# Routed expert units of two sizes, 512 and 256 rows, in a macaron block with a mixture of experts

## What was changed

A routed unit has 512 or 256 rows. Per layer there are 15 full and 9 half units, in a fixed order: three half ones, then three full and one half by turns, and two half ones last. The tables now give each expert full units and, for a rest of at most 256 rows, a half one; full units beyond 15 go to pairs of half ones. Everything of a unit but its weights is cut to its size. The loops of two units are written out, the rows of padding behind each expert's region are 256 in place of 512, and the tables take more VectorE operations.

```diff
-ROUTED_UNITS = (TOP * TOKENS + EXPERTS * (UNIT - 1)) // UNIT
+HALF = UNIT // 2
+HALVES = (TOP * TOKENS + EXPERTS * (HALF - 1)) // HALF
+HALF_UNITS = EXPERTS + 1
+FULL_UNITS = (HALVES - HALF_UNITS) // 2
+ROUTED_UNITS = FULL_UNITS + HALF_UNITS
...
+def slots():
+    left = [("half", 6), ("half", 5), ("half", 4)]
+    rest = [3, 2, 1, 0]
+    for n in range(FULL_UNITS):
+        left.append(("full", FULL_UNITS - 1 - n))
+        if n % 3 == 2 and rest:
+            left.append(("half", rest.pop(0)))
+    left += [("half", 7), ("half", 8)]
+    return left
+SLOTS = slots()
+SLOT_TILES = [UNIT // P if kind == "full" else HALF // P for kind, _ in SLOTS]
...
 def unit_tables(self, dve, chain):
-        chain.then(dve.tensor_tensor(over[:, :, :], count_of[:, :].unsqueeze(2).to_broadcast([P, EXPERTS, EXPERTS]),
-                                     steps.unsqueeze(1).to_broadcast([P, EXPERTS, EXPERTS]), ALU.is_gt))
-        chain.then(dve.tensor_reduce(units_of[:, :], over[:, :, :], AX.X, ALU.add))
...
+        for l in range(2):
+            last = dve.tensor_reduce(units_of[:, l, :], over[:, :, l, :], AX.X, ALU.add)
+        chain.then(last)
+        chain.then(dve.tensor_tensor(units_of[:, 1, :], units_of[:, 1, :], units_of[:, 0, :], ALU.subtract))
...
-def run_steps(eng, step):
-    a = BLOCKS + 4
-    d = a + (UNITS - 1 - a) // 2 * 2
-    for u in range(a):
-        step(u, u)
-    with eng.Fori(a // 2, d // 2) as pair:
-        for j in range(2):
-            step(pair * 2 + j, a + j)
-    for u in range(d, UNITS + 2):
+def run_steps(step):
+    for u in range(UNITS + 2):
         step(u, u)
...
 def load_rows(u, p):
-            sp.dma_start(c["unit_rows"][p][:, :, :], scattered[bass.ds(first, UNIT), :]
+            sp.dma_start(c["unit_rows"][p][:, 0:SLOT_TILES[u], :], scattered[bass.ds(first, SLOT_TILES[u] * P), :]
...
 def fill(self, eng, e):
-        fill = e % 2 * UNIT
-        eng.dma_start(self.scattered[bass.ds(first, UNIT), :].rearrange("(p j) c -> p j c", p=P),
+        fill = e * HALF
+        eng.dma_start(self.scattered[bass.ds(first, HALF), :].rearrange("(p j) c -> p j c", p=P),
...
 def send_rows(u, p):
-            for j in range(UT):
+            for j in range(SLOT_TILES[u]):
                 pool.indirect_dma_start(y_rows, bass.IndirectOffsetOnAxis(ap=number[p][:, j:j + 1], axis=0),
...
 def tensor(self, pe):
-                    three_passes(pe, up_bank[k][:, :], hi[:, 0, cols], lo[:, 0, cols], c["x_hi"][p][:, :],
-                                 c["x_lo"][p][:, :]).then_inc(s["up_done"], 1)
+                    n = cols_of(u)
+                    three_passes(pe, up_bank[k][:, 0:n], hi[:, 0, cols], lo[:, 0, cols], c["x_hi"][p][:, 0:n],
+                                 c["x_lo"][p][:, 0:n]).then_inc(s["up_done"], 1)
...
 def vector(self, dve, chain, between=None):
-                    dve.tensor_copy(c["h_hi"][:, p, k, :], c["h"][:, k, :]).then_inc(s["h_high"], 1)
+                    dve.tensor_copy(c["h_hi"][:, p, k, at], c["h"][:, k, at]).then_inc(s["h_high"], 1)
...
-                    dve.tensor_tensor(c["h_lo"][:, p, k, :], c["h"][:, k, :], c["h_hi"][:, p, k, :].bitcast(F32),
+                    dve.tensor_tensor(c["h_lo"][:, p, k, at], c["h"][:, k, at], c["h_hi"][:, p, k, at].bitcast(F32),
                                       ALU.subtract).then_inc(s["h_split"], 1)
```

More of the change, by code:

```diff
@@ L19, with tiles_of, cols_of, tiles_sent @@
 QT = TILES // QUARTERS
-ROUTED_UNITS = (TOP * TOKENS + EXPERTS * (UNIT - 1)) // UNIT
-UNITS = BLOCKS + ROUTED_UNITS
+HALF = UNIT // 2
[3 more added lines that the diff above has]
+ROUTED_UNITS = FULL_UNITS + HALF_UNITS
+UNITS = BLOCKS + ROUTED_UNITS
+def slots():
[9 more added lines that the diff above has]
+SLOT_TILES = [UNIT // P if kind == "full" else HALF // P for kind, _ in SLOTS]
+def tiles_of(u):
+    return UNIT // P if u < BLOCKS else SLOT_TILES[u - BLOCKS]
+def cols_of(u):
+    return tiles_of(u) * P
+def tiles_sent(v):
+    return 16 * sum(SLOT_TILES[v % 2:v:2])
 REGION = TOKENS + UNIT
@@ L25 @@
 ROW = D + 2
-PAD_SETS = 4
+PAD_SETS = 6
 PAD_ROW = TOP * TOKENS
@@ L37 @@
 C_ID, C_REV, C_STEP, C_REGION, C_UNIT, C_HEAD = (
-    0, 2 * TILES, 2 * TILES + EXPERTS, 2 * TILES + 2 * EXPERTS, 2 * TILES + 3 * EXPERTS, 2 * TILES + 3 * EXPERTS + 32)
+    0, 2 * TILES, 2 * TILES + EXPERTS, 2 * TILES + 3 * EXPERTS, 2 * TILES + 4 * EXPERTS, 2 * TILES + 4 * EXPERTS + 32)
 C_PADROW = C_HEAD + 4
-C_COLS = C_PADROW + 32
+C_INDEX = C_PADROW + 32
+C_OFFSET = C_INDEX + 2 * ROUTED_UNITS
+C_COLS = C_OFFSET + 2 * ROUTED_UNITS
 def wait_past(eng, sem, value):
@@ L153, in routing_buffers @@
         before=sb("before", [P, QT, EXPERTS]), place=[sb(f"place{k}", [P, TILES], I32) for k in range(TOP)],
-        over=sb("over", [P, EXPERTS, EXPERTS]), passed=sb("passed", [P, ROUTED_UNITS, EXPERTS]),
-        moved=sb("moved", [P, ROUTED_UNITS, EXPERTS - 1]), next_row=sb("next_row", [P, EXPERTS]),
+        over=sb("over", [P, EXPERTS, 2, EXPERTS]), passed=sb("passed", [P, 2, ROUTED_UNITS, EXPERTS]),
+        moved=sb("moved", [P, 2, ROUTED_UNITS, EXPERTS - 1]), step_of=sb("step_of", [P, 2, EXPERTS - 1]), next_row=sb("next_row", [P, EXPERTS]),
         fill_row=sb("fill_row", [P, EXPERTS], I32), expert_of=sb("expert_of", [P, ROUTED_UNITS], I32),
@@ L158, in routing_buffers @@
         router_b=sb("router_b", [P, EXPERTS]), earlier=sb("earlier", [P, P], F32R), ones=sb("ones", [P, P], F32R))
-    for name in ("count_of", "units_of", "end_of", "base_of"):
-        r[name] = sb(name, [P, EXPERTS])
-    for name in ("expert_f", "row_f", "row_left"):
+    r["count_of"] = sb("count_of", [P, EXPERTS])
+    for name in ("units_of", "end_of", "base_of"):
+        r[name] = sb(name, [P, 2, EXPERTS])
+    for name in ("expert_f", "row_f"):
+        r[name] = sb(name, [P, 2, ROUTED_UNITS])
+    for name in ("row_left", "expert_left"):
         r[name] = sb(name, [P, ROUTED_UNITS])
@@ L339, in unit_tables @@
         r, const = self.r, self.t["const"]
[L340 to L343, removed]
+        count_of, units_of, end_of, base_of, over, passed, moved, step_of = (
+            r[n] for n in ("count_of", "units_of", "end_of", "base_of", "over", "passed", "moved", "step_of"))
@@ L344, in unit_tables @@
+        expert_f, row_f, row_left, expert_left, next_row = (
+            r[n] for n in ("expert_f", "row_f", "row_left", "expert_left", "next_row"))
+        steps = const[:, C_STEP:C_STEP + 2 * EXPERTS]
         region = const[:, C_REGION:C_REGION + EXPERTS]
-        unit = const[:, C_UNIT:C_UNIT + ROUTED_UNITS]
+        index = const[:, C_INDEX:C_INDEX + 2 * ROUTED_UNITS].rearrange("p (l u) -> p l u", l=2)
+        offset = const[:, C_OFFSET:C_OFFSET + 2 * ROUTED_UNITS].rearrange("p (l u) -> p l u", l=2)
@@ L359, in unit_tables @@
[L359 to L370, removed]
-                                     ALU.subtract))
-        chain.then(dve.tensor_tensor(row_left[:, :], row_left[:, :], passed[:, :, EXPERTS - 1], ALU.mult))
@@ L373, in unit_tables @@
-        chain.then(dve.tensor_tensor(row_f[:, :], row_f[:, :], row_left[:, :], ALU.add))
-        dve.tensor_copy(r["row_of"][:, :], row_f[:, :])
-        dve.tensor_scalar(r["wait_of"][:, :], passed[:, :, EXPERTS - 1], -1.0, 2.0 * self.f + 2.0, ALU.mult, ALU.add)
-        dve.tensor_copy(r["fill_row"][:, :], next_row[:, :]).then_inc(self.s["units_ready"], 1)
-def run_steps(eng, step):
-    a = BLOCKS + 4
-    d = a + (UNITS - 1 - a) // 2 * 2
-    for u in range(a):
-        step(u, u)
-    with eng.Fori(a // 2, d // 2) as pair:
-        for j in range(2):
-            step(pair * 2 + j, a + j)
-    for u in range(d, UNITS + 2):
+        chain.then(dve.tensor_tensor(over[:, :, :, :].rearrange("p e l k -> p e (l k)"),
+                                     count_of[:, :].unsqueeze(2).to_broadcast([P, EXPERTS, 2 * EXPERTS]),
+                                     steps.unsqueeze(1).to_broadcast([P, EXPERTS, 2 * EXPERTS]), ALU.is_gt))
@@ new lines, in unit_tables @@
+        for l in range(2):
+            last = dve.tensor_reduce(units_of[:, l, :], over[:, :, l, :], AX.X, ALU.add)
+        chain.then(last)
+        chain.then(dve.tensor_tensor(units_of[:, 1, :], units_of[:, 1, :], units_of[:, 0, :], ALU.subtract))
+        for l in range(2):
+            last = dve.tensor_tensor_scan(end_of[:, l, :], self.t["ones"][:, 0:EXPERTS], units_of[:, l, :], 0.0,
+                                          ALU.mult, ALU.add)
+        chain.then(last)
+        dve.scalar_tensor_tensor(out=base_of[:, 1, :], in0=units_of[:, 0, :], scalar=float(UNIT), in1=region,
+                                 op0=ALU.mult, op1=ALU.add)
@@ new lines, in unit_tables @@
+        chain.then(dve.tensor_tensor(base_of[:, 0, :], end_of[:, 0, :], units_of[:, 0, :], ALU.subtract))
+        chain.then(dve.scalar_tensor_tensor(out=base_of[:, 0, :], in0=base_of[:, 0, :], scalar=-float(UNIT), in1=region,
+                                            op0=ALU.mult, op1=ALU.add))
+        for l in range(2):
```

(79 more changed lines are left out.)

45 lines of the change are left out of this document (21 added, 24 removed).

## The computation

```python
def ffn(x, w1, b1, w2, b2):                       # w1: 512x128, w2: 128x512
    return gelu(x @ w1.T + b1) @ w2.T + b2

def L0_ffn_ref(x, ...):
    routing = softmax(x @ router_w.T + router_b)
    sel_w, sel_idx = top_k(routing, 2)
    sel_w = sel_w / sel_w.sum(-1, keepdims=True)
    comb = zeros_like(routing).at[arange(U)[:, None], sel_idx].set(sel_w)
    out = ffn(x, shared_w1, shared_b1, shared_w2, shared_b2)
    for e in range(8):
        out += comb[:, e][:, None] * ffn(x, w1[e], b1[e], w2[e], b2[e])
    return out

x = x + 0.5 * L0_ffn_ref(layernorm(x), ...)
x = x + L0_attn_ref(layernorm(x), ...)
x = x + 0.5 * L0_ffn_ref(layernorm(x), ...)
```

## Where the time went without the edit

| | before |
|---|---|
| median of 3 runs | 817.36 us (815.74 to 821.49) |
| profiled execution, its own time | 821.26 us |
| its span | 819.4 us |
| PE busy | 696.2 us (85%) |
| DVE busy | 667.7 us (81%) |
| ACT busy | 505.8 us (62%) |
| POOL busy | 526.9 us (64%) |
| mean granted TensorE clock | 0.912 |

### One profiled run, no edit

The page is one execution under the profiler, slowest core; times in us unless marked ns, Lnnn a source line. Parts: engine busy times, 40 slices in busy tenths (PEclk is TensorE's granted clock), DMA queues, the critical chain, the costliest instruction groups (busy, mean ns, idle before and its releaser), DMA issues.

```text
span 819.4 us, 17204 instructions
## 1 busy us (share of the span) xinstructions
PE 696.2 (85%) x4568; PEld 556.7 (68%) x4568; DVE 667.7 (81%) x1760; ACT 505.8 (62%) x1122; POOL 526.9 (64%) x524
## 2 busy tenths in 40 slices
PE   2699689999997089999999998995989999999930
PEld 2578567888885067677767777764767888888820
DVE  5899979999996378989887895763798999999915
ACT  1576458888896165566745663532646788988820
POOL 2677765776777527777657996684753066676670
PEclk9999989999999589999978996975899999999975
DMA  8011555555551500000000000000143455555419
GB/s 285 26 47 47 172 151 156 170 157 170 169 161 55 176 26 27 2 2 2 1 1 22 22 14 15 14 28 10 43 137 99 117 162 166 172 156 170 120 48 307
DMA packets 67707, 78.38 MB, mean 96 GB/s; under 512 B 9121, under 2 KB 49825, under 8 KB 67361
## 3 DMA queue, kind: packets, MB, share of 16 engines
q1 hardware_dynamic: 57152, 52.80, 22.3%
q0 software_dynamic: 9984, 20.60, 7.5%
q10 hardware_dynamic: 512, 4.26, 1.7%
HBM read 54.95 MB, written 28.00 MB: 101 GB/s over the span
## 4 chain that ended last, share of the span: by engine, by line
PE 62%; DVE 18%; issue 6%; POOL 5%; DMA 4%; ACT 2%; SPq 1%; POOLq 0%; DVEq 0%; ACTq 0%
PE m_bank L63 11%; PE m_bank L65 11%; PE m_bank L64 11%; PE r_score L995 5%; PE r_out L1007 3%; DVE r_probs L1302 3%; POOL y_rows L498 3%; PE m_bank L560 2%; PE m_bank L551 2%; PE r_v L1160 2%; PE r_out L1011 2%; DVE m_h_lo L718 1%; DVE m_h_hi L708 1%; PE r_out L1020 1%; POOL scattered L334 1%
## 5 line engine op out<-in xcount | busy, mean ns | idle before, releaser
L498 POOL DMA_INDIRECT y_rows<-m_y,number x184 | 197.3, 1072 | 60.2 <-issue 59.6
L718 DVE TENSOR_TENSOR m_h_lo<-m_h,m_h_hi 128x512 fp32r<-128x512 f32 x248 | 170.6, 688 | 3.4
L630 ACT ACTIVATE m_h<-m_bank,bias_of 128x512 f32<-128x512 f32 x184 | 128.9, 700 | 43.8 <-PE m_bank L65 40.7
L708 DVE CAST m_h_hi<-m_h 128x512 fp32r<-128x512 f32 x248 | 110.4, 445 | 15.4 <-ACT m_h L630 14.2
L915 POOL TENSOR_TENSOR r_factor<-r_o_var,r_power 128x16 f32<-128x16 f32 x32 | 92.9, 2908 | 27.8 <-DVE r_o_var L1328 27.7
L1302 DVE TENSOR_TENSOR r_probs<-r_score,r_mask 128x512 f32<-128x512 f32 x128 | 85.9, 683 | 16.5 <-PE r_score L995 14.5
L334 POOL DMA_INDIRECT scattered<-late_rows,place x64 | 70.8, 1106 | 32.1 <-issue 18.4
L63 PE MATMUL m_bank<-m_x_hi,m_w_hi 128*128 128x512 f32 x184 | 80.6, 438 | 7.6 <-DVE m_x_lo L675 7.6
L334 POOL DMA_INDIRECT scattered<-rows,place x64 | 67.6, 1056 | 24.6 <-issue 17.1
L65 PE MATMUL m_bank<-m_h_hi,m_w_lo 128*128 128x512 f32 x184 | 73.1, 397 | 0.0
L65 PE MATMUL m_bank<-m_x_hi,m_w_lo 128*128 128x512 f32 x184 | 72.9, 396 | 0.0
(11 more groups left out here) (230 smaller groups left out, 1842.2 us busy)
## 6 DMA issues: line engine op xcount, KB each, us to landing
m_unit_rows<-scattered SPq DMA_DIRECT2D x46, 260.0 KB
m_w_raw<-in_experts SPq DMA_DIRECT2D x46, 258.5 KB, 3.2
m_w_raw<-in_experts SPq DMA_DIRECT2D x46, 256.0 KB, 2.7
scattered<-in_padding ACTq DMA_DIRECT2D x16, 260.0 KB
y_in<-y_rows SPq DMA_DIRECT2D x16, 256.0 KB, 3.8
last_y<-y_rows SPq DMA_DIRECT2D x8, 512.0 KB, 7.3
y_rows<-m_y,number POOLq DMA_INDIRECT x184
x<-in_x SPq DMA_DIRECT2D x4, 512.0 KB, 5.5
```

Of the source, the lines that this page charges most:

```text
L498: pool.indirect_dma_start(y_rows, bass.IndirectOffsetOnAxis(ap=number[p][:, j:j + 1], axis=0), c["y"][p][:, j, :], None).then_inc(s[f"y_se ...
L630: act.activation(c["h"][:, k, :], up_bank[k][:, :], ACT.Gelu_apprx_tanh, bias=bias).then_inc(s["gelu_done"], 1)
L708: dve.tensor_copy(c["h_hi"][:, p, k, :], c["h"][:, k, :]).then_inc(s["h_high"], 1)
L718: dve.tensor_tensor(c["h_lo"][:, p, k, :], c["h"][:, k, :], c["h_hi"][:, p, k, :].bitcast(F32), ALU.subtract).then_inc(s["h_split"], 1)
```

## A guess before measuring

The prediction took TensorE to set the routed part's pace, VectorE close behind, and VectorE to bound half units. Its terms, 12 + 6 + 10 - 3 - 2, gave 23 us less: 794 us, range 782 to 807.

## Timing with the edit

The edit saved 2.5% of the run time.

| | before | after |
|---|---|---|
| median | 816.55 us (814.47 to 821.49, 4 runs) | 797.92 us (794.69 to 803.73, 4 runs) |
| ratio | | 0.975, 95% interval 0.971 to 0.979 |
| profiled execution, its own time | 821.26 us | 803.73 us |
| its span | 819.4 us | 801.9 us |
| PE busy | 696.2 us | 662.4 us |

The account below looks back on a forecast made before the run.

Parts of the forecast that it names:

- A half unit at 4.3 us in place of 6.4: Routed units: a unit of 256 rows takes 4.3 us, bound by VectorE, where a full one takes 6.4 us.
- Layer 1: 12 us for the units, 5 us for the sends: Layer 1's routed part: units take 135 us in place of 147 us, and fewer send calls save 5 us.
- Layer 0: 6 us for the units, 5 us for the sends: Layer 0's routed part: first three half units save nothing, the others gain 6 us; fewer send calls save 5 us.
- The ends of the layers: Behind each layer's last unit: two half units save four GpSimd send calls, 5 us a layer, 10 in all.
- the units' term: Shorter engine work of the half units in the routed part: 12 us less in layer 1, 6 us in layer 0.
- The tables, 3 us: Longer chains of small VectorE operations for the tables cost about 3 us in layer 1, hidden in layer 0.
- the clock, 2 us: Layer 0: some 2 us lost to a clock that falls while TensorE waits longer.
- The way in which it would have ended slower: Routed units: a half unit as long as a full one, held by weight load and engine waits; about 825 us.

## Review

### Why the prediction came near, and which steps were off

The forecast was 794 us (23 us less), the measured time is 797.9 us (18.6 us less, ratio 0.975 with 0.971 to 0.979).

**The main cause is the narrower work of the half units on the engines.** In each layer 23 units of 512 rows became 15 of 512 and 9 of 256, so that fewer rows of padding go through TensorE, VectorE and ScalarE. With the half units computed 512 wide again, and their loads and sends left at 256 rows, the kernel took 828.6 us: the width is worth 30 us, and all else in the change costs about 9 us (5.4 us of it in layer 0, and none in layer 1). Writing out the loops of the kernel before alone gave 820.0 us, ratio 1.001, so none of the gain comes from that.

**A half unit at 4.3 us in place of 6.4: right in size, wrong in cause.** Measured are 4.1 us (three full and one half unit in 23.3 us, a full one in 6.4). The prediction's step was that a half unit is "bound by VectorE", from its two whole weight splits of 683 ns. That failed: with both splits cut to 8 columns in the half units, four units still took 23.4 us and the kernel 798.7 us; VectorE only waited more. TensorE alone did not set it either: a third of its products left out in the half units gave 0.2 us of 0.9 us, the rest came back as waits. So the near size is in part luck. What the runs showed in its place: TensorE's own work on a half unit is 3.25 us (24 products 0.117 us apart and four transposes of 0.11 us), and 0.75 to 0.95 us more are lost behind it, where TensorE waits for VectorE's parts of the full units that follow. TensorE's step with the first product of a full unit and the second of a half one is 5.1 us long (one starts at 154.61 us and ends at 159.69 us), VectorE's work on the full unit in it 6.2 us. With one split of VectorE cut in two full units behind each half one, four units fell from 23.2 to 22.6 us in layer 1, where nearly all of TensorE's lost time went (0.75 to 0.1 us). In layer 0 they fell only from 23.4 to 23.2 us, and what holds the rest there stays open; the kernel's time, 798.7 us, did not move.

**Layer 1: 12 us for the units, 5 us for the sends.** Measured from layer 1's first unit to its end: 15.0 us in place of 17.

**Layer 0: 6 us for the units, 5 us for the sends.** The attention's first load of sent rows came 7.7 us earlier in place of 11, and 1.9 us of that is the scatter's end, which the prediction left in its place (118.85 us in place of 120.72; 119.1 to 120.6 us in the other variants of the changed kernel). The prediction took the first three half units to be empty and the wait to hide them. The third row load waited for the scatter's end (it is issued at 119.54 us), so that unit has rows and its work comes behind the wait; TensorE stood still for 5.2 us, where before it stood for 0.6 us. Only two half units, 8 us of work in place of 19, cover that wait now.

**The ends of the layers: the term that was mis-sized.** The prediction took four send calls less, 5 us a layer, and counted the shorter engine work of the last two units (2.1 us each) in the units' term besides, 9.2 us a layer in all. From the last load of rows to the layer's end 28.3 and 29.3 us were measured in place of 34.8 us, so 6.5 and 5.5 us less. GpSimd's last 16 send calls follow one another with only the 0.3 us between calls, from 757.3 to 779.8 us in layer 1 for five units, as they did before for four (776.3 to 797.5 us): engine work that gets shorter inside that stretch brings nothing. So the layer gains what the units ahead of these calls gain. Before there were 19 full ones, now there are 12 full and 7 half ones: 7 x 2.3 = 16 us, less 1.4 us as the 16 calls took 22.5 us in place of 21.1; measured are the 15.0 us above. With the two last half units moved inward the kernel took 809.8 us, 12 us more (9 us by the ratios, 3 to 15 us as I estimate from their intervals). Its last calls without a wait are 12, for three full units, with 12 full and 9 half units ahead of them: two half units more ahead, 8 us, and four calls less, 5 us, make 3 us a layer, and its trace shows 2.1 us in layer 1. That the sends wait for the landing of earlier ones is not the reason, as a third buffer for the sent rows left the time at 798.2 us and the end at 28.3 us in both layers.

**The tables, 3 us, and the clock, 2 us.** VectorE's chain for the tables took 6.7 us in place of 4.5 us in layer 0 (85.83 to 92.52 us, before 84.99 to 89.45 us) and 7.0 us in place of 4.4 us in layer 1 (593.05 to 600.08 us, before 599.00 to 603.37 us), so 2.7 us of the 3 us expected there. From the attention's first load to layer 1's first unit the profiled execution lost 5.1 us, with these 2.7 us in it. Seven other variants of the changed kernel took 355.4 to 362.0 us for this stretch, at mean granted clocks of 0.89 to 0.92 over the whole execution, the two with the code of before 353.9 and 356.8 us, so the other 2.4 us are within what this stretch spreads. Ahead of layer 0's first rows the granted clock was 0.60 in 105 to 110 us and 0.50 in 120 to 125 us, where before it was 0.50 and 1.00. What that cost was not measured by itself.

**The way in which it would have ended slower** was a half unit as dear as a full one, 825 us. With its engine work at full width it nearly is (5.9 us of 6.4), and the kernel took 828.6 us. So that price was about right, and its condition, a whole weight load or a chain of waits that holds a half unit, did not come.

The Trainium skill (TensorE: Matmul & The Clock Gate, section "Wait — 56ns, not 53.3ns?") has back-to-back matmuls at the higher clock start N / 2.4 GHz plus about 2.5 ns apart. By that page an estimate is 109 ns for 256 columns and 216 ns for 512. This trace comes near, some 7% above, with 0.117 and 0.23 us at a granted clock of 1.00 and a weight load for every product.

### What to carry to other kernels

Where padding fills the units of a pipeline that one engine keeps full, smaller units for the rests can pay, as they did here. Price a small unit by the pace of several units together, not by the busiest engine inside the small one. Put one short unit between long ones and ask which engine is behind in the long unit that follows; cutting VectorE's work in the short one brought nothing here. At the end of a stage, count the calls that the last engine of the chain (here the one that sends) still has to make one behind the other: in these runs what got shorter for the other engines within them was not gained. And look which of the units that are thought to be empty still are when their size changes.

### What the runs showed of the hardware

At a granted clock of 1.00 products of 256 columns start 0.117 us apart and those of 512 columns 0.23 us, with a weight load of 128x128 for each: loads reported at 0.19 us each do not show in the distance of the products. VectorE's operations shrink less: 688 to 420 ns and 432 to 295 ns at half the width, from which I estimate that about 150 ns of each are fixed. An indirect send call of 128 rows mostly holds GpSimd for 0.95 to 1.1 us (up to 1.8 us at layer 1's end), with 0.3 us to the next. From the start of a call to its landing the layers' ends show 2.22 to 2.28 us, while the median over the changed kernel is 3.2 us. The Trainium skill (DMA: Bandwidth & Descriptors, section "Anatomy of one DMA — SWDGE (gpsimd) path") puts the fixed part of such a transfer at about 2.0 us; the landings at the layers' ends are near that, the median is longer.
